# Attention and mixture of experts on one core: maxima 20 steps ahead, paired values, twelve weight buffers, last stage in place with scaling on ScalarE

**Trace summary.** The page is one execution under the profiler, slowest core; times in us unless marked ns, Lnnn a source line. Parts: engine busy times, 40 slices in busy tenths (PEclk is TensorE's granted clock), DMA queues, the critical chain, the costliest instruction groups (busy, mean ns, idle before and its releaser), DMA issues.

```text
span 1703.1 us, 36927 instructions
## 1 busy us (share of the span) xinstructions
PE 1431.1 (84%) x12032; PEld 672.1 (39%) x12032; DVE 1096.2 (64%) x3118; ACT 742.0 (44%) x1186; POOL 241.1 (14%) x381
## 2 busy tenths in 40 slices
PE   6888999999999899999899999897900099998980
PEld 4451133333333233333333333223700098888870
DVE  5559978778788688778678778201789822222226
ACT  2440045555556455555456556574400044444430
POOL 3332000000000000000000000001300134444440
PEclk9995589999999999999999999998955599999995
DMA  6999500311312212303203200002630069899966
GB/s 211 338 350 280 190 6 5 117 54 46 91 43 73 66 39 74 95 9 91 78 9 91 80 5 5 8 8 72 216 111 0 7 197 255 253 260 255 258 162 203
DMA packets 199015, 200.55 MB, mean 118 GB/s; under 512 B 30320, under 2 KB 188016, under 8 KB 197776
## 3 DMA queue, kind: packets, MB, share of 16 engines
q1 hardware_dynamic: 189648, 186.01, 35.5%
q0 software_dynamic: 9216, 12.59, 4.0%
HBM read 145.56 MB, written 57.14 MB: 119 GB/s over the span
## 4 chain that ended last, share of the span: by engine, by line
PE 52%; DMA 14%; DVE 14%; issue 10%; ACT 6%; POOL 2%; POOLq 0%; SPq 0%; DVEq 0%; ACTq 0%
PE banks L1188 14%; PE banks L1227 14%; PE banks L1238 13%; DMA summed<-y_sb,idx_s 13%; ACT probs L690 5%; PE banks L1202 5%; DVE dump L860 4%; DVE top_i L985 2%; DVE top_v L982 2%; DVE logits L989 2%; POOL parts L569 2%; PE banks L1322 2%; PE banks L1388 2%; DVE mpart L864 1%; PE banks L1250 1%
## 5 line engine op out<-in xcount | busy, mean ns | idle before, releaser
L690 ACT ACTIVATE probs<-banks 128x1024 f32<-128x1024 f32 (+3 forms) x640 | 538.6, 893 | 501.9 <-PE banks L1202 408.7
L860 DVE CUSTOM_DVE_ANT_0 dump<-banks,bq_sb 128x512 f32<-128x512 f32 (+3 forms) x896 | 519.5, 630 | 114.7 <-PE banks L1227 113.4
L1227 PE MATMUL banks<-K,Q 96*128 96x512 bf16 (+3 forms) x1280 | 473.1, 378 | 16.5 <-issue 9.8
L1188 PE MATMUL banks<-Q,K 99*128 99x512 bf16 (+3 forms) x1280 | 402.9, 352 | 19.4 <-ACT probs L690 15.3
L1238 PE MATMUL banks<-probs,Vs 128*32 128x512 f32 (+3 forms) x2560 | 300.3, 541 | 0.2 <-ACT probs L690 0.2
L1227 PEld LDWEIGHTS banks<-K,Q 96*128 96x128 bf16 x1280 | 125.0, 98 | 361.0 <-DVE mpart L860 199.9
L864 DVE TENSOR_REDUCE mpart<-banks 128x1 f32<-128x512 f32 (+3 forms) x384 | 190.1, 551 | 68.0 <-PE banks L1227 67.0
L1388 PE MATMUL banks<-xgT,w_sb 128*128 128x128 f32 x1536 | 198.1, 289 | 1.2 <-DVE xgT L1041 1.2
L1388 PEld LDWEIGHTS banks<-xgT,w_sb 128*128 128x128 f32 x1536 | 189.0, 200 | 10.3 <-issue 10.3
L1188 PEld LDWEIGHTS banks<-Q,K 99*128 99x128 bf16 x1280 | 119.5, 98 | 183.4 <-ACT probs L690 122.5
L749 ACT ACTIVATE hid<-banks,b_c 128x128 f32<-128x128 f32 x384 | 108.4, 372 | 129.6 <-PE banks L1388 129.4
(11 more groups left out here) (131 smaller groups left out, 1043.4 us busy)
## 6 DMA issues: line engine op xcount, KB each, us to landing
w_sb<-L_ffn_W SPq DMA_DIRECT2D x240, 256.0 KB
bq_sb<-bias_wide SPq DMA_DIRECT2D x8, 2048.0 KB, 8.8
Q<-q_split SPq DMA_DIRECT2D x32, 384.0 KB, 3.7
K<-k_split SPq DMA_DIRECT2D x32, 384.0 KB, 4.6
v_groups<-v_st SPq DMA_DIRECT2D x8, 1024.0 KB, 5.9
Vs<-v_groups SPq DMA_DIRECT2D x8, 1024.0 KB, 5.3
q_split<-parts SPq DMA_DIRECT2D x16, 384.0 KB, 4.3
k_split<-parts SPq DMA_DIRECT2D x16, 384.0 KB, 3.5
```

Source lines behind the costliest of these rows:

```text
L690: nc.scalar.activation(probs[:, kt % 2, half, :, q0:QB], ps[:, 2 * half:2 * half + 2, q0:QB], ACT.Exp).then_inc(s["exp_done"], 1)
L860: V.tensor_tensor_reduce(out=dump[:, place, 0:width], in0=bank[:, 0:width], in1=bq_sb[:, p, h, col:col + width][:, ::-1], scale=1.0, scala ...
L1188: last = mm(ps[:, h, q0:QB], lhsT=Ks[p][0:ROWS + MROWS, h, kt * P:(kt + 1) * P], rhs=Qs[p][0:ROWS + MROWS, h, qb * QB + q0:(qb + 1) * QB], ...
L1227: mm(ring_bank(g - 1, (qb, kt, h))[:, 0:(hi - lo) * P], lhsT=Qs[p][0:ROWS, h, i * P:(i + 1) * P], rhs=Ks[p][0:ROWS, h, lo * P:hi * P], sta ...
```

**Starting point.**

| stretch, us | what runs | TensorE | VectorE | ScalarE | granted clock | DMA share, GB/s |
|---|---|---|---|---|---|---|
| 130 to 190 | maxima alone | 55.81 | 58.84 | 0.62 | 0.51 | 0.92, 274 |
| 380 to 500 | scores and maxima | 117.05 | 95.09 | 67.13 | 1.00 | 0.22, 63 |
| 1100 to 1160 | scores alone | 55.08 | 2.75 | 45.06 | 1.00 | 0.03, 6 |
| 1230 to 1330 | choice of tokens | 6.18 | 93.17 | 5.09 | 0.54 | 0.15, 52 |
| 1400 to 1500 | experts | 91.16 | 27.67 | 42.42 | 0.98 | 0.91, 257 |
| 1680 to 1690 | last stage | 0.00 | 9.71 | 0.47 | 0.50 | 0.96, 304 |

**Computes.**

```python
def attn(x):                      # x: (2, 2048, 256), 16 heads of 16
    q, k, v = (heads(x @ W.T + b) for W, b in ((WQ, bQ), (WK, bK), (WV, bV)))
    scores = q @ k.T / sqrt(16) + rel_pos_table[clip(i - j + 511, 0, 1022)]
    return merge(softmax(where(j <= i, scores, -inf)) @ v) @ WO.T + bO

def ffn(x):                       # 4096 tokens, 48 experts, cap = 128 tokens an expert
    vals, idx = top_k((x @ Wr.T).T, 128)
    w = softmax(vals)             # over an expert's 128 tokens
    xg = x[idx]                   # (48, 128, 256)
    h = gelu(einsum('ecd,esdm->ecsm', xg, W1) + b1)    # W1: (48, 4, 256, 256)
    y = einsum('ecsm,esmk->ecsk', h, W2) + b2          # W2: (48, 4, 256, 64)
    return zeros.at[idx].add(y.reshape(48, 128, 256) * w)

x = layernorm(x + attn(x))
return layernorm(x + ffn(x))
```

**Patch.** In the attention the maxima run 20 steps ahead of the scores: steps 20 to 39 of a group also carry the maxima of the next group's first 20 steps. The phase with maxima alone has 20 steps, and the last 20 steps of the last group have no maxima. In a step TensorE issues three of the four products for maxima ahead of the scores, and the products with the values come for two steps at once, from four buffers of probabilities. Weights have twelve buffers; two are filled during the attention, ten after the last store of the first normalisation. One transfer brings an expert's first weights, with two rows of 1 KB side by side. Gathers run six experts ahead, and VectorE copies the indices instead of GpSimd. In the last stage each of eight pieces has a buffer of its own, a partition holds four rows that follow each other in DRAM (4 KB), all loads are issued at once, and ScalarE scales in place, but for half of the last piece.

```diff
-WLOADS = S + 1
+WBUF, LOW = 12, 2
+LATER = 8
+GAHEAD = 6
+NIDX = 8
+WLOADS = 2
 PAIR = 2 * P
 PAIRS = T // PAIR
-FBUF, FT = 4, 4
+FT = 4
 CHUNKS = TILES // FT
 QFREE, VFREE, RFREE = 4, 4, 2
 SCORE_STEPS = [0, 4, 12, 24]
 GROUP_STEPS = 40
+NPROB = 4
+AHEAD = 20
+ROWS_AT = {5: (0, 2), 21: (0, 3), 25: (1, 0), 33: (1, 1)}
+OUT_AT = {1: (-1, 3), 5: (0, 0), 13: (0, 1), 25: (0, 2)}
...
+def max_step(t):
+
+    return ((t + AHEAD) // GROUP_STEPS,) + unit_of_step((t + AHEAD) % GROUP_STEPS)
...
+def body_steps(g):
+    return range(GROUP_STEPS - AHEAD if isinstance(g, int) and g < 0 else 0, GROUP_STEPS)
...
-        w1_sb = sb("w1_sb", [P, NBUF, S, DT, M], F32)
-        w2_sb = sb("w2_sb", [P, NBUF, S, 2 * KO], F32)
+        w1_of = [sb(f"w1_{w}", [P, S, DT, M], F32) for w in range(LOW)]
+        w2_of = [sb(f"w2_{w}", [P, S, 2 * KO], F32) for w in range(LOW)]
...
-            probs = sa("probs", [P, 2, 2, 2, QB], F32)
+            probs = sa("probs", [P, NPROB, 2, 2, QB], F32)
...
-        fin_in = sc("fin_in", [P, FBUF, FT, D], F32)
-        fin_out = sc("fin_out", [P, FBUF, FT, D], F32)
-        fstats = sc("fstats", [P, 2, FT, 6], F32)
-        fmv = sc("fmv", [P, 2, FT, 2], F32)
-        fvar = sc("fvar", [P, 2, FT], F32)
-        fstd = sc("fstd", [P, 2, FT], F32)
-        frstd = sc("frstd", [P, 2, FT], F32)
+        with ExitStack() as hs:
+            sh = sb_in(hs)
+            w1_of += [sh(f"w1_{w}", [P, S, DT, M], F32) for w in range(LOW, WBUF)]
+            w2_of += [sh(f"w2_{w}", [P, S, 2 * KO], F32) for w in range(LOW, WBUF)]
+        fin = sc("fin", [P, CHUNKS, FT, D], F32)
...
         def expert_load(sp, e, n):
 
-            for sl in range(S):
-                sp.dma_start(w1_sb[:, n, sl, :, :],
-                             W1[bass.ds(e, 1), sl].rearrange("e (t p) m -> p (e t) m", p=P)).then_inc(w_loaded[n], 16)
-            sp.dma_start(w2_sb[:, n, :, :],
-                         W2[bass.ds(e, 1)].rearrange("e s (p j) k -> p (e s) (j k)", p=P)).then_inc(w_loaded[n], 16)
+            sp.dma_start(w1_of[n][:, :, :, :], W1[e:e + 1].rearrange("e s (p t) m -> p (e s) t m", p=P)
+                         ).then_inc(w_loaded[n], 16)
...
+                if has_before:
+                    store_att(g - 1, hg - 1 + p, 1 - p, NQB - 1)
+                    if has_next:
+
+                        sp.wait_ge(s["pv_done"], GROUP_STEPS * g)
+                        load_bias_k(next_hg, 1 - p)
+                        load_values(next_hg, 1 - p)
+                max_rows(g, p, 2)
+                store_att(g, hg, p, 0)
+                store_att(g, hg, p, 1)
                 if has_two_on:
 
                     sp.wait_ge(s["negmax_done"], NQB * g + NQB)
                     load_bias_q(hg + 1, p)
-                    for c in range(4):
+                max_rows(g, p, 3)
+                if has_next:
+                    max_rows(g + 1, 1 - p, 0)
+                store_att(g, hg, p, 2)
+                for c in range(4):
+                    if c == 2 and has_next:
+                        max_rows(g + 1, 1 - p, 1)
...
+            for e in range(LOW, WBUF):
+                expert_load(sp, e, e)
...
-            with sp.Fori(0, E // NBUF - 1) as i:
-                for n in range(NBUF):
-                    sp.wait_ge(s["yT_ready"], NBUF * i + n + 1)
-                    expert_load(sp, NBUF * i + NBUF + n, n)
+            for k in range(E - WBUF):
+                sp.wait_ge(s["yT_ready"], k + 1 + LATER * k // (E - WBUF - 1))
+                expert_load(sp, WBUF + k, k % WBUF)
...
-                return flat[bass.ds(c * FT * P, FT * P), :].rearrange("(v p) n -> p v n", p=P)
+                return flat[bass.ds(c * FT * P, FT * P), :].rearrange("(p v) n -> p v n", v=FT)
...
+            for c in range(CHUNKS):
+                sp.dma_start(fin[:, c], sum_rows(acc_dram, c)).then_inc(acc_loaded[c], 16)
+            for c in range(CHUNKS):
+                sp.wait_ge(s["fin_done"], c + 1)
+                if c == CHUNKS - 1:
+                    sp.wait_ge(s["fin_done_v"], 1)
+                sp.dma_start(sum_rows(out_flat, c), fin[:, c]).then_inc(s["fin_stored"], 16)
...
-            def gather(e, n):
-                nc.gpsimd.tensor_copy(idx_c[:, n, :], idx[:, bass.ds(e, 1)]).then_inc(s["idx_copied"], 1)
+            def gather(e, j):
                 hold(pool, s["idx_copied"], e + 1, s["pool_passed"])
                 nc.gpsimd.indirect_dma_start(
-                    out=xg[:, n], out_offset=None, in_=x1_dram,
-                    in_offset=bass.IndirectOffsetOnAxis(ap=idx_c[:, n, :], axis=0)).then_inc(gathered[n], 16)
-
-            def scatter(e, n, more):
-
-
-                nc.gpsimd.tensor_copy(idx_s[:, n, :], idx[:, bass.ds(e, 1)]).then_inc(s["idx_kept"], 1)
+                    out=xg[:, j % NBUF], out_offset=None, in_=x1_dram,
+                    in_offset=bass.IndirectOffsetOnAxis(ap=idx_c[:, j % NIDX, :], axis=0)
+                    ).then_inc(gathered[j % NBUF], 16)
+
+            def scatter(e, w, more):
+
                 if more:
-                    hold(pool, s["xg_turned"], e + 1, s["pool_passed"])
-                    gather(e + NBUF, n)
-                hold(pool, s["idx_kept"], e + 1, s["pool_passed"])
+                    hold(pool, s["xg_turned"], e + GAHEAD - NBUF + 1, s["pool_passed"])
+                    gather(e + GAHEAD, w + GAHEAD)
...
-                            wait(act, s["pv_done"], step - 1)
-                        nc.scalar.activation(probs[:, kt % 2, half, :, q0:QB],
+                            wait(act, s["pv_done"], step - NPROB + 1)
+                        nc.scalar.activation(probs[:, kt % NPROB, half, :, q0:QB],
...
+            def fin_root(c):
+                act.wait_ge(s["fin_var"], c + 1)
+                nc.scalar.activation(fstd[:, c], fvar[:, c], ACT.Sqrt).then_inc(s["fin_std"], 1)
+
+            def fin_norm(c, pieces):
+                act.wait_ge(s["fin_shift"], c + 1)
+                for v in pieces:
+                    last = nc.scalar.activation(fin[:, c, v], fin[:, c, v], ACT.Identity, bias=fshift[:, c, v:v + 1],
+                                                scale=frstd[:, c, v:v + 1])
+                last.then_inc(s["fin_done"], 1)
+
+            fin_root(0)
             for c in range(CHUNKS):
-                act.wait_ge(s["fin_var"], c + 1)
-                nc.scalar.activation(fstd[:, c % 2], fvar[:, c % 2], ACT.Sqrt).then_inc(s["fin_std"], 1)
+                if c + 1 < CHUNKS:
+                    fin_root(c + 1)
+                fin_norm(c, range(FT) if c + 1 < CHUNKS else range(FT // 2))
...
+            def group_dve(g, p):
+
+                for t in body_steps(g):
+                    dg, qb, kt = max_step(t)
+                    pm = p if dg == 0 else 1 - p
+                    if has_max(g, t):
+                        if qb == 0 and kt == 0:
+                            dve.wait_ge(biasq_loaded[pm], 8 * (g + dg - pm) + 16)
+                        maxima(g, pm, t)
+                    if t in SCORE_STEPS and has_out(g, t + 1):
+                        dq, q = OUT_AT[t + 1]
+                        take_output(g + dq, q)
+                    if has_rows(g, t):
+                        dq, q = ROWS_AT[t]
+                        finish_rows(g + dq, q, ring_bank(g, ("rows", t)))
+                    if has_out(g, t):
+                        dq, q = OUT_AT[t]
+                        normalise(g + dq, q, ring_bank(g, ("out", t)))
+                    if has_max(g, t) and kt == 4 * qb + 3:
+                        negate_max(g + dg, qb)
...
+                V.tensor_copy(idx_s[:, n, :], idx[:, bass.ds(e, 1)])
...
-            def fin_norm(c):
+                V.tensor_scalar(fvar[:, c], fmv[:, c, :, 1], EPS, None, ALU.add).then_inc(s["fin_var"], 1)
+
+            def fin_scales(c):
                 dve.wait_ge(s["fin_std"], c + 1)
-                V.reciprocal(frstd[:, c % 2], fstd[:, c % 2]).then_inc(s["fin_rstd"], 1)
+                V.reciprocal(frstd[:, c], fstd[:, c]).then_inc(s["fin_rstd"], 1)
                 dve.wait_ge(s["fin_rstd"], c + 1)
-                wait(dve, s["fin_stored"], 16 * (c - FBUF + 1))
-                for v in range(FT):
-                    last = V.tensor_scalar(fin_out[:, c % FBUF, v], fin_in[:, c % FBUF, v], fmv[:, c % 2, v, 0:1],
-                                           frstd[:, c % 2, v:v + 1], ALU.subtract, ALU.mult)
-                last.then_inc(s["fin_done"], 1)
+                V.scalar_tensor_tensor(fshift[:, c], fmv[:, c, :, 0], -1.0, frstd[:, c], ALU.mult, ALU.mult
+                                       ).then_inc(s["fin_shift"], 1)
 
             fin_stats(0)
             for c in range(CHUNKS):
                 if c + 1 < CHUNKS:
                     fin_stats(c + 1)
-                fin_norm(c)
+                fin_scales(c)
+            c = CHUNKS - 1
+            for v in range(FT // 2, FT):
```

(215 more changed lines are left out.)

119 lines of the change are left out of this document (44 added, 75 removed).

**Effect.** The kernel now needs 1.2% more time.

The changed kernel takes 1723.31 us, the median of 4 runs (1718.44 to 1724.81), against 1702.22 us before (4 runs). The ratio is 1.0117, 95% interval 1.009 to 1.0143: slower by 1.2%. The profiled execution took 1718.44 us and its span is 1716.6 us, 13.5 us more than before.

| stretch | before, us | after, us | difference |
|---|---|---|---|
| first maximum to the first scores | 88.3 | 45.2 | -43.0 |
| first scores to the last store of the attention | 954.4 | 1028.8 | +74.4 |
| that store to the first gather | 183.5 | 183.1 | -0.3 |
| first gather to the end of the last scatter | 310.8 | 301.2 | -9.6 |
| last stage | 34.6 | 26.2 | -8.4 |

What follows compares the result with a forecast made beforehand. Three stages in turn take the time, with TensorE busy 117.05 of 120 us in the attention loop and setting the experts' pace. Gains of 27 + 5 + 10 + 5 = 47 us give 1657 us, range 1625 to 1684.

Steps and rivals of the forecast that it cites:

- values in pairs: Attention, order inside a step: values issued for two steps at once, with TensorE nearly full; estimated 5 us gained over all groups.
- Three maxima first: Mixed attention steps: TensorE waits for VectorE, 0.2 us in each of 280, 56 us lost, 1713 us; chance of slower 0.04.
- Maxima 20 steps ahead and not 40: Attention: 20 steps from the first phase and 20 from the last become 20 mixed ones; 30 us less 3 for waits.
- The expert stage: First gather to last scatter: fewer loads beside it, TensorE sets the pace, 310.8 us becomes 301; 10 us gained.
- The last stage: After the experts, 34.6 us: scaling moves to ScalarE, 8.4 MB need 28 us plus 4 of latency; 5 us gained.

**Why the prediction was wrong.**

The prediction was 1657 us (1625 to 1684), 47 us faster: 27 us from the maxima running 20 steps ahead, 5 from the pairs, 10 from the experts, 5 from the last stage, and nothing lost to the new order inside a step. The kernel became 21 us slower. With the new order alone undone it took 1666.4 us, inside the range.

**The main cause: values in pairs.** The products with the values came for two steps at once. The prediction gave this pairing 5 us of gain, because TensorE was busy 117 of 120 us; it named no wait that the pairs would shorten. The pairing costs 35 us: the changed kernel with the values of one step at a time takes 1688.1 us in place of 1723.3, and with the maxima interleaved as well the pairing costs 67 us (1733.5 against 1666.4). This is the step of the prediction that failed.

How it costs is seen best at the end of the attention, where no maxima run and VectorE has next to nothing to do. L1285 are the products with the values, L1232 the scores, L723 the exponentials. TensorE there in the changed kernel (timeline: start us, us, engine, line, operation, what; in brackets the idle time before and its releaser):

```profile
1172.18 1.92 PE L1285 MATMUL banks<-probs,Vs 128*32 128x512 f32 x16
1174.04 1.04 PE L1232 MATMUL banks<-Q,K 99*128 99x512 bf16 x4
1175.76 0.60 PE L1232 MATMUL banks<-Q,K 99*128 99x512 bf16 x2 [0.68 <-ACT probs L723]
1176.68 0.61 PE L1232 MATMUL banks<-Q,K 99*128 99x512 bf16 x2 [0.31 <-ACT probs L723]
1177.21 1.92 PE L1285 MATMUL banks<-probs,Vs 128*32 128x512 f32 x16
```

ScalarE, same kernel:

```profile
1169.65 3.77 ACT L723 ACTIVATE probs<-banks 128x1024 f32<-128x1024 f32 x4 [1.26 <-PE banks L1232]
1174.68 3.77 ACT L723 ACTIVATE probs<-banks 128x1024 f32<-128x1024 f32 x4 [1.26 <-PE banks L1232]
```

ScalarE with values of one step at a time:

```profile
1141.29 3.90 ACT L723 ACTIVATE probs<-banks 128x1024 f32<-128x1024 f32 x4 [0.27 <-PE banks L1232]
1145.46 3.91 ACT L723 ACTIVATE probs<-banks 128x1024 f32<-128x1024 f32 x4 [0.27 <-PE banks L1232]
```

TensorE of that kernel, without a wait:

```profile
1140.65 1.04 PE L1232 MATMUL banks<-Q,K 99*128 99x512 bf16 x4
1141.62 1.06 PE L1285 MATMUL banks<-probs,Vs 128*32 128x512 f32 x8
1142.61 1.28 PE L1232 MATMUL banks<-Q,K 99*128 99x512 bf16 x4
1143.82 1.06 PE L1285 MATMUL banks<-probs,Vs 128*32 128x512 f32 x8
```

Two steps take 5.03 us with pairs (1169.65 to 1174.68) and 4.17 us without. While TensorE makes 16 products for two steps of values, ScalarE runs out of scores and idles 1.26 us. Then TensorE makes the scores of the next step (1174.04 us) and has no values to go on with, so it waits 0.68 and 0.31 us for ScalarE before it can make the scores of the step after. The scores have one set of four banks, and each half of a step's scores must wait for the exponential of the same half in the step before. The product with the values was the work that filled TensorE's wait for the exponentials, in every step; the pairs take it away from every other one. The four buffers of probabilities loosened a wait that did not bind: in the kernel before, from 220 to 1170 us, every wait of ScalarE's exponentials in the trace ended with a product of the scores (93.1 us) or of their bias (408.1 us), none with a product of the values. The Trainium skill, "PSUM — Partial Sum Buffer", section "Engine vs sequencer instructions", says that products start and complete in program order; the trace agrees, since the scores of 1174.04 us stand behind the 16 products, although ScalarE was done with all their banks at 1173.4 us (1169.65 + 3.77).

This end of the attention holds only about 4 us of the cost (56.4 us from the last product for maxima to the last store, against 52.5 with one step at a time). The rest lies in the 300 mixed steps, which carry maxima as well: 3.24 us each against 3.15, 29 us in all in the traces. There the same unevenness meets VectorE too, through the ring of three banks. In the changed kernel TensorE passes from one row of values to the next with two sets of maxima (L1274) between them, and waits for VectorE's reductions:

```profile
652.01 1.92 PE L1285 MATMUL banks<-probs,Vs 128*32 128x512 f32 x16
...
656.42 0.39 PE L1274 MATMUL banks<-K,Q 96*128 96x512 bf16 x1 [0.18 <-DVE mpart L907]
657.03 0.39 PE L1274 MATMUL banks<-K,Q 96*128 96x512 bf16 x1 [0.22 <-DVE mpart L907]
...
658.44 1.92 PE L1285 MATMUL banks<-probs,Vs 128*32 128x512 f32 x16
```

From 500 to 980 us TensorE is idle 42.2 us with pairs and 30.0 without. A heavily loaded VectorE is not needed for this: with VectorE reading at most 256 columns of each product for the maxima, the pairs still cost 36 us (1660.9 against 1624.9), TensorE was idle 30.1 against 13.2 us in the same 480 us, and its loads for the scores waited 51.1 us for exponentials, against 6.1 without pairs. How the cost in the mixed steps divides between waits for ScalarE and waits for VectorE is not shown. Nor is the length of the row of products what counts most: with the two values set apart inside the same step the kernel took 1735.9 us, although two steps at the end of the attention then took 4.79 us and not 5.03.

**Three maxima first, the rival named in the prediction.** In a step TensorE now issues three of the four products for maxima ahead of the scores. The prediction left this out of its sum and named it as the way to the other side: TensorE would wait for VectorE, 0.2 us in each of 280 mixed steps, 56 us, and 1713 us in all. Mixed steps did lengthen by 0.19 us, but this order alone does not account for it. With values of one step at a time it cost 21.7 us (1688.1 against 1666.4), 3.15 against 3.09 us a step, and by the wait that was named: TensorE's weight loads for maxima waited 175 us for VectorE's reductions from 500 to 980 us, against 109 with maxima and scores interleaved. Beside pairs it saves 10 us (1723.3 against 1733.5). So the rival was right in its wait, and its time came near the measured one by luck: most of the loss comes from the pairs, which it does not mention.

**Maxima 20 steps ahead and not 40, 27 us of gain.** Right in kind. With only the two changes of order undone, the attention takes 1023.0 us from the first maximum to the last store, against 1042.7 before: 20 us gained, 7 less than forecast. The sum took it that mixed steps stay as they were, at 3.0 us; they took 3.05 before and 3.09 now. So the mixed steps took 74 us more where 60 were counted, and the two ends 94 us less where 90 were counted. With order and pairs as changed, the lead is worth 36 us (1759.1 us with the lead at 40 steps).

**The expert stage, 10 us of gain.** Measured 9.6 us in the traces of the two kernels; the seven other kernels that were run with the new stage took 299 to 305 us for it, against 310.8 before. The number is right by luck, as two steps of the sum missed. TensorE's time for an expert was put at 5.95 us, 5.4 from one expert's second product to the next and 0.5 for the transposes of tokens, which were said to lie outside. They lie inside, in the kernel before as in the changed one (L1377, the line between the products of 1643.77 and 1649.20 us):

```profile
1648.76 0.22 PE banks L1377 x2
```

At 5.43 us an expert the same sum would give 276 us and not 301. The gain was then limited by the scatters in series, which the sum had taken out of the way and which carry most of the chain from 1438 us on.

**The last stage, 5 us of gain.** Measured 8.4 us. The term was sized by 304 GB/s and 4 us of latency, which is 28 + 4 = 32 us and so a gain of 2.6 us; the 5 us do not follow from it. The stage moved 8.4 MB in 26.2 us, 320 GB/s with the latency in it. The transfers did not set its end: from 1697.7 us on the chain goes through ScalarE's scaling, 2.0 to 2.1 us for a piece, piece upon piece.

Sum of what was measured: the stages behind the attention gained 18 us (15 expected); the shorter lead gained 20 us; the pairs and the order together took 57 us (1723.3 against 1666.4).

**What to carry to other kernels.**

Before work is batched that no other engine waits for at once, such as the products with the values here, look at what the engine would do in the step that loses it: here scores and exponentials share one set of banks, and every step needed its own filler. A high busy share of TensorE (117 of 120 us) does not show that a new order is free; the timeline of two neighbouring steps shows what fills each wait. Price the order inside the loop apart from what a change does at its ends: here the ends and the stages behind gave 37 us (1703.5 to 1666.4), and the new order took 57.

**What the runs showed that was not expected.**

Two edits of order were far from additive: three maxima first cost 21.7 us without pairs and gave 10 us with them. A lighter VectorE made the kernel 62 to 63 us faster, with pairs or without (1723.3 to 1660.9, 1688.1 to 1624.9), though it was busy only 173.04 of 240 us with full maxima: about 13 us of that are the phase with maxima alone (45.2 against 32.1 us with pairs), in whose last part the granted clock differed too (1.00 from 160 us on with light maxima, 0.50 up to 175 us with full ones). The rest is the loop, where TensorE waits for banks that VectorE holds: its weight loads for maxima waited 105 us for VectorE's reductions from 500 to 980 us with full maxima, 50 us with light ones.
